# Spreading columns to rows with two fp32r matmuls of a high and a low part in place of one fp32 matmul, in a four-layer graph network kernel

## The chip, the cores and the metric

The kernel runs on one core of a Trainium2 chip. The metric is device microseconds (us) of one execution; lower is better. TensorE (PE in the profile) multiplies, VectorE (DVE), ScalarE (ACT) and GpSimd (POOL) work element by element, SyncE (SP) issues most DMAs.

## The reference, cut to what matters

There are 1250 nodes with 768 features and 20000 edges sorted by target. Four graph layers follow each other; each adds its result to its input and normalises. Layers 0 and 2 weigh edges by attention, layers 1 and 3 by degree.

```
def gat(x, src, dst, W, a_src, a_dst):         # layer 0: 4 heads of 512, then one of 768; layer 2: two of 768
    h = x @ W
    e = leaky_relu((h @ a_src)[src] + (h @ a_dst)[dst], 0.2)
    ex = exp(e - segment_max(e, dst)[dst])
    alpha = ex / segment_sum(ex, dst)[dst]
    return segment_sum(alpha[:, None] * h[src], dst)

def gcn(x, src, dst, W):                       # layer 1 once, layer 3 twice
    h = x @ W
    dinv = rsqrt(degree)
    return segment_sum(h[src] * (dinv[src] * dinv[dst])[:, None], dst)

for layer in (L0, L1, L2, L3):
    x = layernorm(x + layer(x))
```

## The kernel before, in words

**Dense form.** The edges are turned once into a 1250 by 1250 matrix of edge counts, kept in DRAM in 10 blocks of 125 source nodes. An attention layer makes, block by block, a tile of weights: source node on the 125 partitions, target node along the row. A sum over edges is then a matmul of that tile with `h`. All large matmuls run in fp32r, with every operand split into a high part (rounded to fp32r) and a low part (the remainder, rounded), in three passes (high by high, high by low, low by high).

**Stages.** `program` calls the same stages on every engine: `graph`, `turn_input` (x transposed), `head_scores`, then for each of the four heads of layer 0 `product` (x @ W of the head, line L1742), `across` (weights tile and sums with target nodes along the row, L1805, in NC1 = 3 chunks of 418 targets, 10 source blocks each) and `product_sum` (the head's part of the second GAT's product, L1658, while DVE finds the masked maxima of the next head, L1285). `fold` and `columns` prepare the second GAT of layer 0, `along` (L1872, targets on the partitions) sums it. Layers 1 to 3 use `product`, `across` and `along` again.

**What the change touches: columns that become rows.** Per-node scalars stand as columns: partition p, column t is node 125 t + p. The tile work needs them as rows copied to all partitions (`x_row`, `y_row`, `r_row`).
- PE's `row` (L1633, matmul at L1636) does it: for each of the 10 columns one fp32 matmul whose stationary operand is that column broadcast to 125 (or 128) columns and whose moving operand is the 125 by 125 identity `ident`. ACT's `row` (L898, L902) copies the three PSUM banks to SBUF. There are 19 such rows: 14 are x and y rows (`xcol`, `ycol`; hooks `x_mm`, `y_mm` in `product`, and `columns`), 3 are the source scores of heads 1 to 3 (in `product_sum`), one is the source score in `fold`, one is the degree row (`degree_mm`).
- PE's `row_of_sums` (L1789, L1793) does the same for the inverted weight sums, in four pieces of 105 columns; before it PE sums the tile's weights over partitions (L1827). It runs once per chunk in the five `across` with attention: 15 times.
- DVE makes the columns. `columns` (L1344 to L1352) forms `mcol`, `xcol`, `ycol`; `take_scores` (L1219) copies a head's scores; `weights_summed` (L1412, L1424 and L1426) adds eps to the sums and inverts them. Chained operations go through `link`, which increments a semaphore and waits for it.

**Order around the change.** Each engine runs its instructions in the written order; the engines meet at semaphores alone. Within `across`, DVE's steps of a chunk are three passes over a tile (L1377, L1384, L1391); the sums of the chunk before come in at step 2 (`SUMS_AT`), its scaled results at step 3 and 4 (L1436, L1444). At the end of a chunk PE waits for `r_ready` of DVE, issues `row_of_sums`, and goes on with the next chunk. In `fold`, DVE first waits for the head sums in DRAM (`sum_added`, a DMA), then copies `score_sum` to `score`; PE's source row read `score_sum` itself.

```
def row(n, k, col, parts, bank=5):                      # PE, L1633
    pe.wait_ge(row_ready, n["rows"] + k)
    for t in range(T):
        last = pe.matmul(ps[:parts, bank + t // 4, (t % 4) * P:(t % 4 + 1) * P],
                         col(t).broadcast_to([P, parts]), ident[:P, :P], start=True, stop=True)
    last.then_inc(row_mm, 1)
```

Of the kernel before, what the change touches and what calls it, by code (L numbers as in the profile page):

```python
# [27 lines left out]
ALU = mybir.AluOpType  # L28
# [6 lines left out]
P = 125  # L35
# [9 lines left out]
PIECE = 105  # L45
PIECES = (0, 105, 210, TW - 105)
# [39 lines left out]
def build(nc, x, src, dst, L0_W1, L0_a1s, L0_a1d, L0_b1, L0_W2, L0_a2s, L0_a2d, L0_b2, L1_W, L1_b,  # L86
# [9 lines left out]
    with ExitStack() as ctx:  # L96
# [43 lines left out]
        ident = at("ident", [128, 128], F32)  # L140
# [4 lines left out]
        s08 = at("s08", [P, T], F32)  # L145
        s02 = at("s02", [P, T], F32)
        pair_max = at("pair_max", [P, 2], F32)
        amax = at("amax", [P, T], F32)
        mcol = at("mcol", [P, T], F32)
        xcol = at("xcol", [P, T], F32)  # L150
        ycol = at("ycol", [P, T], F32)
        deg = at("deg", [P, T], F32)
        dinv = at("dinv", [P, T], F32)
        b_col = at("b_col", [128, HEADS * KH + 2 * KD], F32)
        rden = at("rden", [P, 2, 2], F32)
        rcol = at("rcol", [PIECE, len(PIECES)], F32)
        stats = at("stats", [P, 2, 2, 6], F32)
        mv = at("mv", [P, 2, 2], F32)
        rstd = at("rstd", [P, 2], F32)
        eps_col = at("eps_col", [P, 1], F32)  # L160
# [40 lines left out]
        def graph(name, shape, dt):  # L201
            size = mybir.dt.size(dt)
            for n in shape[1:]:
# [65 lines left out]
        r_mm, r_out = sem("r_mm"), sem("r_out")  # L269
# [16 lines left out]
        START = dict(wp=0, dot=0, av=0, q=T, sp=0, sc=1, rows=3, mp=T // 2, step=GRAPH_STEPS + 6, xy=1, tile=0, gat=0,  # L286
                     acc=0, c1=0, f1=0, den=0, elu=0, c2=0, y=T, ln=0, chunks=0, ml=T // 2)
        HEAD = dict(wp=KH // 2, dot=KH, av=1, q=2 * T, sp=T // 2, sc=0, rows=3, mp=T // 2,
                    step=6 + NC1, xy=1, tile=T * NC1, gat=T * NC1, acc=T * NC1, c1=NC1, f1=KH * NC1, den=NC1,
# [5 lines left out]
        def after_heads():  # L295

            n = {k: START[k] + HEAD[k] * HEADS for k in START}
            return dict(n, q=n["q"] - T, rows=n["rows"] - 3, mp=n["mp"] - T // 2, ml=n["ml"] - T // 2, step=n["step"] - 6, xy=n["xy"] - 1)
# [144 lines left out]
        def program(eng, do):  # L443
# [6 lines left out]
            def head(hd, more):  # L450
# [5 lines left out]
                         f1=n["f1"] + KH * NC1, elu=n["elu"] + KH * NC1, step=n["step"] + NC1)  # L456
                do.product_sum(before, n, hd, more)
                if more:
                    n = dict(n, q=n["q"] + T, rows=n["rows"] + 1, mp=n["mp"] + T // 2, ml=n["ml"] + T // 2, xy=n["xy"] + 1,
                             step=n["step"] + 6, sp=n["sp"] + T // 2)  # L460
                    do.product(n, KD, HID, "rows", None, hd + 1, None)

            with eng.Fori(0, HEADS - 1) as hd:
# [4 lines left out]
            n = dict(n, mp=n["mp"] + T // 2, step=n["step"] + 3, rows=n["rows"] + 1)  # L468
            do.columns(n)
            n = dict(n, xy=n["xy"] + 1, rows=n["rows"] + 2, step=n["step"] + 3)  # L470
# [13 lines left out]
                     f1=n["f1"] + KD * NC1)  # L484
# [189 lines left out]
        def _(pool):  # L674
# [4 lines left out]
            def graph():  # L679
                nc.gpsimd.memset(ident[:], 0.0).then_inc(graph_step, 1)  # L680
                nc.gpsimd.memset(ones[:], 1.0).then_inc(graph_step, 1)
                pool.wait_ge(graph_step, 2)
                nc.gpsimd.affine_select(out=ident[:], in_=ident[:], compare_op=ALU.not_equal, fill=1.0, base=0,
# [126 lines left out]
        def _(act):  # L810
# [276 lines left out]
        def _(dve):  # L1087
# [9 lines left out]
            def graph():  # L1097
# [79 lines left out]
                nc.vector.reciprocal(dinv[:], dinv[:]).then_inc(dinv_ready, 1)  # L1177
                assert chain[0] + T + 2 == GRAPH_STEPS, chain[0]
# [40 lines left out]
            def take_scores(n, hd):  # L1219

                link = chain_from(step, n["step"])
                link(nc.vector.tensor_copy(score[:], score8[:, :, ds(2 * hd, 2)]))
                source_columns(link)

            def product_sum(before, n, hd, more):
# [30 lines left out]
                def last_max():  # L1256
                    max_pair(T // 2 - 1)
                    columns(dict(n, mp=n["mp"] + T // 2, step=n["step"] + 3))
# [4 lines left out]
                             then=(lambda t, r: split_block(dict(n, q=n["q"] + T), KD, t, r)) if more else None)  # L1263

# [39 lines left out]
            def product(n, kb, width, beside, scale, hd, rest):  # L1304
# [29 lines left out]
                if beside == "scores":  # L1334
                    def last_max():
                        max_pair(T // 2 - 1)
                        columns(dict(n, mp=n["mp"] + T // 2, step=n["step"] + (2 if hd is None else 3)))
# [603 lines left out]
```

## Time and profile before

| | |
|---|---|
| time, median of 3 runs | 2256.91 us (2254.75 to 2265.63) |
| the profiled execution's own time | 2254.11 us |
| its span, first to last instruction | 2252.4 us |
| mean granted TensorE clock | 0.915 of full speed |
| busy: PE, DVE, ACT, POOL | 83%, 62%, 33%, 23% of the span |

The page gives for each engine its busy time; the groups of instructions by line say what they did and what ended the idle time before them ("<-"). PE appears twice: PE for MATMUL, PEld for LDWEIGHTS, the load of the stationary operand, which can run beside a matmul. One fp32 matmul of the program stands in the trace as two LDWEIGHTS and two MATMUL records, one fp32r matmul as one of each; the trace prints fp32r inputs of a matmul as f32. So 19 rows of 10 are 380 records of L1636, and 15 times 4 pieces are 120 of L1793.

### The profile page before, as it was taken

What the parts mean: (1) busy time and instruction counts of PE and PEld (TensorE: products, weight loads), DVE (VectorE), ACT (ScalarE), POOL (GpSimd) and SP (SyncE); (2) the same over time, 40 slices, a digit from 0 to 9 for tenths busy, and PEclk for the clock granted to TensorE, in tenths of its full rate; (3) what the DMA queues carried; (4) which work ended last, traced back from release to release, by engine and by line L of the source; (5) the groups of instructions that cost most, each with busy time, mean ns of one, the idle gap of its engine ahead of it and who ended that gap; (6) DMA issues with size and microseconds to landing.
All of it is one profiled execution on the core that took longest, in us unless ns stands there. A gap on an engine that the chain in (4) does not pass through costs nothing. (4 is left out here: it accounts for less than half of the span.)

```text
span 2252.4 us, 33209 instructions
## 1 busy us (share of the span) xinstructions
PE 1873.5 (83%) x9544; PEld 1692.2 (75%) x9544; DVE 1402.2 (62%) x2506; ACT 745.5 (33%) x1409; POOL 514.2 (23%) x387
## 2 busy tenths in 40 slices
PE   6775688977988797979649898998899998899995
PEld 4554367966887697869648897968797898899985
DVE  8998559754965695388467736544952487433344
ACT  0112234523542353235234422223331244333221
POOL 3222105221512242043241102300520021120012
PEclk9887689989999799989869998999899999999998
DMA  6112221341143115311632221411200222211023
GB/s 237 34 32 63 89 81 48 76 96 45 44 97 64 57 36 124 65 39 41 137 114 81 71 68 56 132 54 54 58 20 25 69 83 77 66 41 34 26 76 98
DMA packets 107106, 158.17 MB, mean 70 GB/s; under 512 B 46553, under 2 KB 69213, under 8 KB 105985
## 3 DMA queue, kind: packets, MB, share of 16 engines
q1 hardware_dynamic: 96801, 119.59, 17.4%
q0 software_dynamic: 10208, 37.43, 7.8%
q8 instruction: 43, 0.70, 0.1%
q14 instruction: 54, 0.44, 0.1%
HBM read 115.42 MB, written 41.58 MB: 70 GB/s over the span
## 5 line engine op out<-in xcount | busy, mean ns | idle before, releaser
L1805 PE MATMUL ps<-p_hi,h_hi 125*128 125x418 f32 x840 | 295.2, 380 | 89.3 <-DVE p_lo L1391 51.3
L1742 PE MATMUL ps<-w_hi,ys_hi 128*125 128x384 f32 (+1 forms) x840 | 306.7, 365 | 26.9 <-ACT ys_hi L910 14.9
L1742 PE MATMUL ps<-w_lo,ys_hi 128*125 128x384 f32 (+1 forms) x840 | 303.7, 362 | 0.0
L1742 PE MATMUL ps<-w_hi,ys_lo 128*125 128x384 f32 (+1 forms) x840 | 303.2, 361 | 0.0
L1805 PE MATMUL ps<-p_hi,h_lo 125*128 125x418 f32 x840 | 286.0, 370 | 0.0
L1872 PE MATMUL ps<-h_hi,p_hi 125*125 125x384 f32 (+1 forms) x800 | 203.3, 357 | 62.3 <-DVE p_lo L1391 53.5
L1805 PEld LDWEIGHTS ps<-p_hi,h_hi 125*128 125x128 f32 x840 | 168.1, 200 | 108.8 <-DVE p_lo L1391 57.5
L1805 PE MATMUL ps<-p_lo,h_hi 125*128 125x418 f32 x660 | 245.7, 372 | 0.0
L981 ACT ACTIVATE tb<-tb,s 125x418 f32<-125x418 f32 (+1 forms) x250 | 144.7, 587 | 222.1 <-DVE tb L1377 221.2
L1384 DVE SCALAR_TENSOR_TENSOR tb<-tb,c_in 125x418 f32<-125x418 f32 (+1 forms) x250 | 183.8, 735 | 48.6 <-ACT tb L981 38.4
L1377 DVE SCALAR_TENSOR_TENSOR tb<-x_row,s,y_row 125x418 f32<-125x418 f32 (+3 forms) x250 | 194.2, 784 | 25.2 <-ACT y_row L902 15.2
L758 POOL TENSOR_TENSOR acc<-acc,tb 125x418 f32<-125x418 f32 x135 | 164.8, 1221 | 179.9 <-DVE tb L1384 178.3
L1872 PEld LDWEIGHTS ps<-h_hi,p_hi 125*125 125x125 f32 x800 | 146.1, 194 | 79.4 <-DVE p_lo L1391 44.4
L1872 PE MATMUL ps<-h_lo,p_hi 125*125 125x384 f32 (+1 forms) x800 | 197.1, 349 | 0.0
L1742 PEld LDWEIGHTS ps<-w_hi,ys_hi 128*125 128x125 f32 x840 | 160.3, 191 | 44.7 <-issue 23.7
L1569 PE MATMUL ps<-oh_src,oh_dst 125*125 125x416 bf16 (+1 forms) x600 | 136.9, 389 | 48.0 <-DVE oh_dst L1143 47.5
L1805 PEld LDWEIGHTS ps<-p_hi,h_lo 125*128 125x128 f32 x840 | 168.6, 201 | 4.1 <-issue 0.2
L1742 PEld LDWEIGHTS ps<-w_hi,ys_lo 128*125 128x125 f32 x840 | 159.8, 190 | 11.9
L1742 PEld LDWEIGHTS ps<-w_lo,ys_hi 128*125 128x125 f32 x840 | 160.4, 191 | 11.0
L1325 DVE SCALAR_TENSOR_TENSOR h_lo<-ps,h_hi 125x512 f32 (+3 forms) x60 | 46.8, 780 | 192.6 <-ACT h_hi L932 192.0
L1569 PEld LDWEIGHTS ps<-oh_src,oh_dst 125*125 125x125 bf16 x600 | 89.8, 157 | 92.4 <-DVE oh_dst L1143 62.1
L992 ACT ACTIVATE p_hi<-tb 125x418 fp32r<-125x418 f32 (+1 forms) x250 | 122.1, 488 | 105.9 <-DVE tb L1384 75.5
(159 smaller groups left out, 3290.5 us busy)
## 6 DMA issues: line engine op xcount, KB each, us to landing
c_in<-counts_dram SPq DMA_DIRECT2D x180, 102.1 KB
mask_in<-masks_dram SPq DMA_DIRECT2D x60, 305.2 KB
ws<-in_L_gnn_W_dram SPq DMA_DIRECT2D x46, 384.0 KB, 3.4
heads_dram<-add POOLq DMA_DIRECT2D x40, 375.0 KB, 5.1
c_in<-counts_dram SPq DMA_DIRECT2D x200, 61.0 KB
y_dram<-ev POOLq DMA_DIRECT2D x30, 375.0 KB, 4.5
ev<-y_dram SPq DMA_DIRECT2D x30, 375.0 KB
ev<-in_x_dram SPq DMA_DIRECT2D x20, 375.0 KB
```

Source lines behind the costliest of these rows:

```text
L758: nc.gpsimd.tensor_tensor(acc[:], acc[:], tb[:, s % RING, :], ALU.add).then_inc(acc_done, 1)
L981: nc.scalar.activation(tb[:, s % RING, 0:width], tb[:, s % RING, 0:width], ACT.Exp, bias=s02[:, s:s + 1]).then_inc(e_ready, 1)
L992: nc.scalar.activation(p_hi[:, s % RING, 0:width], tile, ACT.Copy).then_inc(p_high, 1)
L1325: nc.vector.scalar_tensor_tensor(out=h_block(h_lo, width, t), in0=ps_block(product_bank(r, beside == "rows"), width), scalar=1.0 if scale ...
L1377: nc.vector.scalar_tensor_tensor(out=tb[:, s % RING, 0:width], in0=x_row[:P, ds(off, width)], scalar=s08[:, s:s + 1], in1=y_row[:, ds(off, ...
L1384: nc.vector.scalar_tensor_tensor(out=tb[:, s % RING, 0:width], in0=tb[:, s % RING, 0:width], scalar=1.0, in1=c_in[:, s % RING, 0:width], o ...
L1569: last = pe.matmul(ps[:P, 3 * r + k, 0:w], oh_dst[:, slot, :], oh_src[:, slot, o:o + w], start=start, stop=stop)
L1742: last = pe.matmul(ps[:P, product_bank(r, with_rows) + j, 0:bw], (ys_hi, ys_lo)[a][:, r, k, :], w[b][:, o:o + bw], start=(k == 0 and m == ...
L1805: last = pe.matmul(ps[:, first_bank(fb, c) + f, 0:TW], h_view((h_hi, h_lo)[a], width)[:, s, f * 128:(f + 1) * 128], (p_hi, p_lo)[b][:, s % ...
L1872: last = pe.matmul(ps[:P, bank + 2 * r + j, 0:w], (p_hi, p_lo)[a][:, s % RING, r * P:(r + 1) * P], h_view((h_hi, h_lo)[b], D)[:, s, j * HA ...
```

## The change

Every column that is spread gets a high part (a copy to fp32r, which rounds) and a low part (the column minus the high part, in fp32r). PE then issues, for each column, two fp32r matmuls that accumulate into the same PSUM place, in place of one fp32 matmul. The identity is held as fp32r. A row's pieces become 126 columns wide (`RW`), of which ACT copies 125 of each; the pieces of the sums become 106 wide and overlap. DVE gets the splits as new linked operations: two for the source scores (`source_parts`), two for x and y together (in `columns`, where `ycol` becomes a link too), two for the degree at the end of `graph`, two for each inverted sum, whose chain now counts on a semaphore of its own (`r_step`). PE's source rows wait for the low part (`step` + 3 in place of + 1; in `fold` a new wait). The score rows of `scores_mm` (L1699) stay in fp32.

```diff
-PIECE = 105
-PIECES = (0, 105, 210, TW - 105)
+PIECE = 106
+PIECES = (0, 104, 208, TW - 106)
+RW = P + 1
...
             def row(dest, parts, n, k, bank=5):
                 act.wait_ge(row_mm, n["rows"] + k + 1)
                 for j in range(3):
-                    w = min(4, T - 4 * j) * P
-                    last = nc.scalar.activation(dest[:parts, 4 * P * j:4 * P * j + w], ps[:parts, bank + j, 0:w], ACT.Copy)
+                    k = min(4, T - 4 * j)
+                    last = nc.scalar.activation(dest[:parts, 4 * P * j:4 * P * j + k * P].rearrange("p (k q) -> p k q", q=P),
+                                                ps[:parts, bank + j, 0:k * RW].rearrange("p (k q) -> p k q", q=RW)[:, :, 0:P], ACT.Copy)
...
                 nc.vector.reciprocal(dinv[:], dinv[:]).then_inc(dinv_ready, 1)
+                dve.wait_ge(dinv_ready, 1)
+                nc.vector.tensor_copy(degrow[0][:], dinv[:]).then_inc(dinv_ready, 1)
+                dve.wait_ge(dinv_ready, 2)
+                nc.vector.tensor_tensor(degrow[1][:], dinv[:], degrow[0][:].bitcast(F32), ALU.subtract).then_inc(dinv_ready, 1)
...
                 link(nc.vector.tensor_copy(score[:], score8[:, :, ds(2 * hd, 2)]))
+                source_parts(link)
                 source_columns(link)
...
+            def source_parts(link):
+                link(nc.vector.tensor_copy(srcrow[0][:], score[:, :, 0]))
+                link(nc.vector.tensor_tensor(srcrow[1][:], score[:, :, 0], srcrow[0][:].bitcast(F32), ALU.subtract))
...
-                nc.vector.scalar_tensor_tensor(out=ycol[:], in0=score[:, :, 1], scalar=SLOPE, in1=mcol[:],
-                                               op0=ALU.mult, op1=ALU.subtract).then_inc(xy_ready, 1)
+                link(nc.vector.scalar_tensor_tensor(out=ycol, in0=score[:, :, 1], scalar=SLOPE, in1=mcol[:],
+                                                    op0=ALU.mult, op1=ALU.subtract))
+                link(nc.vector.tensor_copy(xyrow[0][:], xycol[:]))
+                nc.vector.tensor_tensor(xyrow[1][:], xycol[:], xyrow[0][:].bitcast(F32), ALU.subtract).then_inc(xy_ready, 1)
...
                 link(nc.vector.tensor_copy(score[:], score_sum[:]))
+                source_parts(link)
                 source_columns(link)
...
-                nc.vector.reciprocal(rcol[:], total).then_inc(r_ready, 1)
+                link(nc.vector.reciprocal(rcol[:], total))
+                link(nc.vector.tensor_copy(rrow[0][:], rcol[:]))
+                nc.vector.tensor_tensor(rrow[1][:], rcol[:], rrow[0][:].bitcast(F32), ALU.subtract).then_inc(r_ready, 1)
...
-            def row(n, k, col, parts, bank=5):
+            def row(n, k, cols, parts, bank=5):
+
                 pe.wait_ge(row_ready, n["rows"] + k)
                 for t in range(T):
-                    last = pe.matmul(ps[:parts, bank + t // 4, (t % 4) * P:(t % 4 + 1) * P],
-                                     col(t).broadcast_to([P, parts]), ident[:P, :P], start=True, stop=True)
+                    for i in range(2):
+                        last = pe.matmul(ps[:parts, bank + t // 4, (t % 4) * RW:(t % 4 + 1) * RW],
+                                         cols[i][:, t:t + 1].broadcast_to([P, parts]), ident_r[:P, :RW], start=(i == 0), stop=(i == 1))
                 last.then_inc(row_mm, 1)
...
                     pe.wait_ge(ev_scaled, n["f1"] + 1)
-                    pe.wait_ge(step, n["step"] + 1)
+                    pe.wait_ge(step, n["step"] + 3)
                     source_row(n, 0)
...
             def fold(n):
                 pe.wait_ge(score_ready, n["sc"])
                 banks_free(n)
-                row(n, 0, lambda t: score_sum[:, t, 0:1], P)
+                pe.wait_ge(step, n["step"] + 3)
+                row(n, 0, srcrow, P)
...
                     for j, o in enumerate(PIECES):
-                        last = pe.matmul(ps[:, sum_bank(fb, c), o:o + PIECE], rcol[:, j:j + 1].broadcast_to([PIECE, 128]),
-                                         ident[:PIECE, :PIECE], start=True, stop=True)
+                        for i in range(2):
+                            last = pe.matmul(ps[:, sum_bank(fb, c), o:o + PIECE], rrow[i][:, j:j + 1].broadcast_to([PIECE, 128]),
+                                             ident_r[:PIECE, :PIECE], start=(i == 0), stop=(i == 1))
```

**The order at DVE, inverted sums.** DVE in `across` of a head, the sums of the chunk before; `rcol` is the inverted sum, `rrow` its parts. Before:

```order
L1424 TENSOR_SCALAR rcol<-ps 105x4
L1186 ISA
L1426 RECIPROCAL rcol<-rcol 105x4
L1374 REGISTER_ALU
L1377 SCALAR_TENSOR_TENSOR tb<-x_row,s_73,y_row 125x418
```

and with the change:

```order
L1435 TENSOR_SCALAR rcol<-ps 106x4
L1189 ISA
L1437 RECIPROCAL rcol<-rcol 106x4
L1189 REGISTER_ALU
L1438 CAST rrow_hi<-rcol 106x4
L1189 REGISTER_ALU
L1439 TENSOR_TENSOR rrow_lo<-rcol,rrow_hi 106x4
L1385 REGISTER_ALU
L1388 SCALAR_TENSOR_TENSOR tb<-x_row,columns__73,y_row 125x418
```

Two operations, each behind the wait of a link, now stand between the reciprocal and the next tile pass.

**The order at PE, `fold` and `columns`.** PE's three rows ahead of the second GAT of layer 0, with the semaphores that each waits for; `parts__74` holds all high and low parts. Before:

```order
L1636 MATMUL ps<-ident,score_sum 125x125 [waits gemm_dve,ev_scaled,gemm_act,r_out,score_ready,agg2_read,row_ready,xt_ready]
L1636 MATMUL ps<-ident,score_sum 125x125 x9
L1636 MATMUL ps<-ident,xcol 125x125 [waits xy_ready,ones_set,row_ready,fold_low,fold_high]
L1636 MATMUL ps<-ident,xcol 125x125 x9
L1636 MATMUL ps<-ident,ycol 125x125 [waits row_ready]
L1636 MATMUL ps<-ident,ycol 125x125 x9
```

and with the change:

```order
L1651 MATMUL ps<-ident,parts__74 125x126 [waits ev_scaled,gemm_dve,r_out,gemm_act,agg2_read,score_ready,step,row_ready,xt_ready]
L1651 MATMUL ps<-ident,parts__74 125x126 x19
L1651 MATMUL ps<-ident,parts__74 125x126 [waits xy_ready,ones_set,row_ready,fold_low,fold_high]
L1651 MATMUL ps<-ident,parts__74 125x126 x19
L1651 MATMUL ps<-ident,parts__74 125x126 [waits row_ready]
L1651 MATMUL ps<-ident,parts__74 125x126 x19
```

The order of the rows stays; each has 20 matmuls in place of 10, and the first now waits for `step` of DVE too.

**The order at DVE, `fold`.** DVE at the start of `fold`, behind its wait for the head sums; `columns__73` holds `s08` and the other small columns. Before:

```order
L1360 MEMSET h_hi 125x10x2
L1361 MEMSET h_lo 125x10x2
L1362 COPY score<-score_sum 125x20
L1266 TENSOR_SCALAR s_73<-score 125x10
L1267 TENSOR_SCALAR s_74<-score 125x10
```

and with the change:

```order
L1370 MEMSET h_hi 125x10x2
L1371 MEMSET h_lo 125x10x2
L1372 COPY score<-score_sum 125x20
L1270 CAST parts__74<-score 125x10
L1271 TENSOR_TENSOR parts__74<-score,parts__74 125x10
L1274 TENSOR_SCALAR columns__73<-score 125x10
L1275 TENSOR_SCALAR columns__73<-score 125x10
```

The subtraction of L1271 is what PE's first row of `fold` waits for.

## Rows read from the trace of the kernel before

**Rows 1.** Timeline, PE: start, length, instruction, records, [idle before it].

```profile
320.23 2.35 PE L1636 MATMUL ps<-ident,ycol 125*125 125x125 f32 x20
...
1979.33 2.39 PE L1636 MATMUL ps<-ident,dinv 125*128 125x125 f32 x20
...
372.03 0.87 PE L1827 MATMUL ps<-ones,acc 125*105 125x1 f32 x8 [0.49 <-issue]
...
423.74 0.35 PE L1805 MATMUL ps<-p_lo,h_hi 125*128 125x418 f32 x1
423.93 0.35 PE L1805 MATMUL ps<-p_hi,h_lo 125*128 125x418 f32 x1
...
1146.06 4.53 PE L1636 MATMUL ps<-ident,xcol 125*125 125x125 f32 x20 [37.42 <-POOL h_lo L801]
```

**Rows 2.** Single lines, weight loads and one matmul: ns shortest/median/longest, first and last start, form.

```profile
L1636 PEld LDWEIGHTS ps<-ident,ycol x140: 183/188/189, 320.0 to 1782.6; 125*125 125x125 f32 x140
L1636 PE MATMUL ps<-ident,ycol x140: 270/273/371, 320.2 to 1782.7; 125*125 125x125 f32 x140
...
L1742 PEld LDWEIGHTS ps<-w_hi,ys_hi x840: 183/185/328, 270.3 to 2148.3; 128*125 128x125 f32 x168
...
L1681 PEld LDWEIGHTS ps<-XT,wa x108: 80/85/133, 249.9 to 1716.5; 128*2 128x2 f32 x72, 128*8 128x8 f32 x36
...
L1569 PEld LDWEIGHTS ps<-oh_src,oh_dst x600: 132/137/232, 12.9 to 201.4; 125*125 125x125 bf16 x150
```

**Rows 3.** Timeline of DVE and PE, end of columns; last, who waited for L1351.

```profile
309.16 0.17 DVE L1350 TENSOR_TENSOR xcol<-score,mcol 125x10 f32<-125x10 f32 x1
309.36 0.17 DVE L1351 SCALAR_TENSOR_TENSOR ycol<-score,mcol 125x10 f32<-125x10 f32 x1
309.58 2.45 PE L1636 MATMUL ps<-ident,xcol 125*125 125x125 f32 x20 [0.45 <-DVE ycol L1351]
...
  PE ps L1636: 1.2, 3
```

**Rows 4.** Windows (one chunk), timeline at its end, who waited for L1426.

```profile
376.50:401.80 25.30, 25.05 (x139) 24.04 (x138) 24.88 (x39) 15.35 (x28) 10.89 (x10) 1.00 0.16 39
...
400.51 0.18 DVE L1426 RECIPROCAL rcol<-rcol 105x4 f32<-105x4 f32 x1
400.90 1.11 PE L1793 MATMUL ps<-ident,rcol 105*128 105x105 f32 x8
...
  PEld ps L1793: 1.9, 4
```

**Rows 5.** Timeline, source row of head 1; then the group of L1658.

```profile
431.51 0.17 DVE L1222 COPY score<-score 125x20 f32 x1
...
437.12 2.35 PE L1636 MATMUL ps<-ident,score 125*125 125x125 f32 x20
...
L1658 PE MATMUL ps<-w_hi,ys_hi 128*125 128x384 f32 x160 | 60.3, 377 | 43.1 <-issue 43.0
```

**Rows 6.** Timeline of fold, all engines.

```profile
1106.22 2.42 PE L1636 MATMUL ps<-ident,score_sum 125*125 125x125 f32 x20 [1.23 <-DVE add L1233]
1108.74 1.34 ACT L902 ACTIVATE x_row<-ps 125x500 f32<-125x500 f32 x3 [3.22 <-PE ps L1636]
1111.35 0.18 DVE L1362 COPY score<-score_sum 125x20 f32<-125x20 f32 x1
1112.23 1.46 DVE L1285 CUSTOM_DVE_ANT_0 junk<-x_row,masks_all 125x1250 bf16<-125x1250 f32 x1 [0.29 <-DVE s L1267]
1116.43 0.84 ACT L974 ACTIVATE h_hi<-ev 125x768 fp32r<-125x768 f32 x1 [6.36 <-DMA ev<-heads_dram]
1140.70 0.17 DVE L1351 SCALAR_TENSOR_TENSOR ycol<-score,mcol 125x10 f32<-125x10 f32 x1
```

**Rows 7.** Timeline, PE after an idle time; windows just behind it (PEclk is third from last).

```profile
1162.13 0.98 PE L1872 MATMUL ps<-h_hi,p_hi 125*125 125x384 f32 x2 [7.61 <-DVE p_lo L1391]
...
1162.20:1166.00 3.80, 3.80 (x12) 3.80 (x13) 3.80 (x6) 2.94 (x6) 3.03 (x2) 0.50 0.10 29
```

More of the change, by code:

```diff
@@ L144, in build @@
         score_sum = at("score_sum", [P, T, 2], F32)
[L145 to L153, printed above, removed]
+        columns_ = at("columns_", [P, 8, T], F32)
+        s08, s02, amax, mcol, xcol, ycol, deg, dinv = (columns_[:, i, :] for i in range(8))
+        xycol = columns_[:, 4:6, :]
+        parts_ = at("parts_", [P, 8, T], F32R)
+        xyrow, srcrow, degrow = (parts_[:, 0:2, :], parts_[:, 2:4, :]), (parts_[:, 4, :], parts_[:, 5, :]), (parts_[:, 6, :], parts_[:, 7, :])
+        few = at("few", [P, 16], F32)
+        pair_max, rstd, eps_col = few[:, 0:2], few[:, 2:4], few[:, 4:5]
+        rden, mv = (few[:, o:o + 4].rearrange("p (a b) -> p a b", a=2) for o in (8, 12))
         b_col = at("b_col", [128, HEADS * KH + 2 * KD], F32)
-        rden = at("rden", [P, 2, 2], F32)
         rcol = at("rcol", [PIECE, len(PIECES)], F32)
+        rrow = [at(f"rrow_{part}", [PIECE, len(PIECES)], F32R) for part in ("hi", "lo")]
         stats = at("stats", [P, 2, 2, 6], F32)
-        mv = at("mv", [P, 2, 2], F32)
-        rstd = at("rstd", [P, 2], F32)
-        eps_col = at("eps_col", [P, 1], F32)
         params = at("params", [1, 4], I32)
@@ L1257, in last_max @@
                     max_pair(T // 2 - 1)
-                    columns(dict(n, mp=n["mp"] + T // 2, step=n["step"] + 3))
+                    columns(dict(n, mp=n["mp"] + T // 2, step=n["step"] + 5))
                 blocks_ahead(dve, lambda t, r: split_block(n, KH, t, r), finish, started,
@@ L1336, in last_max @@
                         max_pair(T // 2 - 1)
-                        columns(dict(n, mp=n["mp"] + T // 2, step=n["step"] + (2 if hd is None else 3)))
+                        columns(dict(n, mp=n["mp"] + T // 2, step=n["step"] + (2 if hd is None else 5)))
                     assert T // 2 == 2 * 2 + 1
@@ L1754, in x_mm @@
                     pe.wait_ge(xy_ready, n["xy"] + k)
-                    row(n, k, lambda t: xcol[:, t:t + 1], P, bank)
+                    row(n, k, xy_parts(0), P, bank)
                 def y_mm():
-                    row(n, k + 1, lambda t: ycol[:, t:t + 1], P, bank)
+                    row(n, k + 1, xy_parts(1), P, bank)
                 def degree_mm():
                     pe.wait_ge(agg2_read, 2 * n["c2"] + 1)
-                    row(n, 0, lambda t: dinv[:, t:t + 1], 128, 0)
+                    pe.wait_ge(dinv_ready, 3)
+                    row(n, 0, degrow, 128, 0)
                 hooks = {"rows": {1: x_mm, 3: y_mm}, "scores": {3: x_mm, 4: y_mm}, "degree": {3: degree_mm},
@@ L1771, in columns @@
                 pe.wait_ge(xy_ready, n["xy"] + 1)
-                row(n, 0, lambda t: xcol[:, t:t + 1], P)
-                row(n, 1, lambda t: ycol[:, t:t + 1], P)
+                row(n, 0, xy_parts(0), P)
+                row(n, 1, xy_parts(1), P)
             def fold(n):
```

35 lines of the change are left out of this document (19 added, 16 removed).

## The prediction

> **What bounds the kernel now.** I read the busy shares first (the table above): PE 83% and DVE 62%, so neither is the limit everywhere, and the change has to be priced place by place. Then the timeline around each of the 19 spread rows and 15 rows of sums, to see PE's pace in them; then the list of weight loads, to see what sets that pace; then the waits on each side of DVE's small operations.
>
> PE's pace in a spread row is the main question. A row of 20 records takes 2.35 us [rows 1]; the last record alone is 0.27 us long [rows 2], so the starts are (2.35 - 0.27) / 19 = 0.109 us apart. The reader should see that this is not set by the moving columns. The degree row has the same 125 moving columns and 128 stationary ones in place of 125, and is slower: (2.39 - 0.27) / 19 = 0.112 us. The sums over partitions (L1827) move a single column through 105 stationary ones and still take 0.87 us for 8 records [rows 1], some 0.09 us each once the last one's latency of about 0.2 us is off. So a record waits for its stationary operand. The list of weight loads says the same: 125 fp32 columns take 188 ns, 2 to 8 columns 85 ns [rows 2], which is (188 - 85) / 123 = 0.84 ns for each further column, or 105 ns for 125.
>
> The same list prices the fp32r load, since the large products load fp32r: 125 columns take 185 ns [rows 2], as long as in fp32. Only the bf16 load of the one-hot products is shorter, 137 ns. And fp32r moves its columns fast: 418 of them in 0.19 us from start to start [rows 1], 0.45 ns each, so 126 need 57 ns, well below the 105 of the load. Loads run beside matmuls in both forms: in the products with 418 columns a load of some 0.19 us hides in a pace of 0.19 us.
>
> **The change part by part.**
>
> *PE.* Before, a column costs one fp32 matmul: two loads and two matmul records, 2 x 0.109 us. After, it costs two fp32r matmuls: again two loads of the same 125 columns and two records. If the load sets the pace, a record stays at 0.109 us and a row at 2.2 us: PE gains nothing, in the 380 records of the rows or in the 120 of the sums. Bounds for an fp32r record with so few moving columns, a form that this trace does not show: from below 57 + 5 = 62 ns (its columns at the fp32r rate, and the 5 ns by which the 109 exceed the 105 of the load); from above 218 ns, the whole fp32 matmul that it replaces. I take 109, because the row nearest to it is the fp32 record with the same stationary operand, and the fp32r load is as long as that one's. By the Trainium skill's page "FP8 and Floating Point Precision", section "TensorE Precision Notes", a true fp32 matmul makes four passes through the array; by that rule alone two single-pass matmuls would be half of it, as an estimate 19.6 us less over the 19 rows. The one-column matmuls speak against it here.
>
> What PE does gain is the tail: a row's last record moves 126 columns in 57 ns in place of some 105, so ACT may start about 0.05 us sooner. Over some ten places where ACT's copy is waited for that is -0.5 us.
>
> *DVE, inverted sums.* A linked small operation starts 0.20 us after the one before (309.16 and 309.36 [rows 3]). Two more make 0.40 us for each of 15 sums. In the chunks of the four heads DVE is the limit, or as good as: 24.88 of 25.30 us busy in one, beside PE with 25.05 [rows 4]. Its other work there queues behind the added operations. So in a head the sums of the first two chunks, which DVE takes in the second and third, cost 0.40 us each. At the second one PE also stands directly behind the reciprocal (its end 400.69, PE at 400.90); the list of who waited for it shows 4 such cases among 15, one for each head [rows 4]. That is the same 0.40 us, not another one. The last chunk's sums come when DVE has no tiles left, and those of layer 2 lie where PE is the limit and does not wait for the reciprocal: nothing. 8 x 0.40 = +3.2 us; bounds 0 and 15 x 0.40 = 6.0.
>
> *DVE, x and y.* `xy_ready` comes two operations later, 0.40 us. In the three products with scores PE already waits for `ycol` there (0.45 us in the first; 1.2 us in 3 cases [rows 3]), so all of it is added: +1.2 us. In heads 1 to 3 `columns` runs in `product_sum` and the x row follows a block of the next product later; PE is not in the list of those waiting there. Upper bound for all seven 2.8 us.
>
> *DVE, source scores and degree.* In `product_sum` DVE copies the scores at 431.51 and PE comes to the row at 437.12 without having idled [rows 5]: 0.40 us more hide in over 5 us, three times. These three rows are themselves followed by PE's idle time in the same stage (43.1 us over the four heads [rows 5]), so PE's price in them counts little either way; 16 rows are left that PE's price would touch. The splits of head 0, in the first product, are followed by DVE's wait for that product's first block, and those of the degree lie beside PE's wait for the input's DMAs. If these covers were gone: 5 x 0.40 = 2.0 us.
>
> *`fold`.* Here the order matters. Before, PE made the source row straight from `score_sum`, at 1106.22, while DVE still waited for a DMA; DVE's copy came at 1111.35 [rows 6]. Now the row waits for DVE's copy and two splits: 1111.35 + 3 x 0.20 = some 1112.0. PE's last matmul ended at 1106.22 - 1.23 = 1104.99, so it will have idled for 7.0 us; behind an idle time of 7.61 us the granted clock was 0.50, which is the 1.2 GHz level [rows 7]. At that level a row takes 4.53 us [rows 1]. PE's row then ends at 1116.5, ACT's copy of 1.34 us [rows 6] at 1117.9, and DVE's first masked maximum starts 5.7 us later than at 1112.23. `ycol`, which ended at 1140.87, comes at 1146.6, with its split at 1147.0. PE waited for GpSimd's low parts until 1146.06 [rows 1] anyway. What is late next is therefore DVE, by 1.0 us; at full clock (row 2.35 us) it would be 1144.9, and nothing. ACT's first conversion waits for the copy too, 1117.9 for 1116.43, but that chain is paced by its DMAs [rows 6]. I take +1.0 us, bounds 0 and 2.
>
> *ACT.* The copy reads 4 pieces of 125 out of 126; I take its length as unchanged. The wider pieces of the sums add one column: nothing.
>
> Sum: 3.2 + 1.2 + 1.0 - 0.5 = **+4.9 us**. The profiled execution took 2254.1 us, 2.8 below the median of the runs shown. That gives 2259.0 on its own time and 2261.8 on the median; I say **2260**, +0.2%. About 0.5% (11.3 us) is what a measurement of this kernel can tell from no change.
>
> **The rivals.**
>
> *A, slower: fp32r is slow with few moving columns.* Place: all 16 rows on PE's path and the sums. Nothing in the trace has fewer than 384 moving fp32r columns, so nothing excludes it; for it speaks only that gap, against it that the pace of 418 columns leaves no room for a large fixed cost. At the upper bound of 218 ns a row is 20 x 0.109 = 2.2 us longer, 16 rows 35 us, and the sums 15 x 8 x 0.112 = 13 us at most: 2295 to 2308. It decides from about 15 ns more per record on (16 x 20 + 120 = 440 records for the 6.4 us that lie between +4.9 and the 0.5%).
>
> *B, faster: the passes set the pace, not the load.* If a record falls to 62 ns, 16 rows gain 320 x 0.047 = 15 us and the sums up to 120 x 0.05 = 6: 2239 to 2245. Against it stand the one-column matmuls and the 185 ns of the fp32r load; for it, that in an fp32 record load and columns are about equally long, so that I separate them by small differences. It is also the case in which the change does what its words suggest; in my forecast PE's work is not shortened at all.
>
> *C, all added operations show.* 6.0 + 2.8 + 2.0 + 2.0 = 12.8 us on the median: 2270. It is the upper end of the forecast's own range, not a case with a mechanism of its own.
>
> **How the numbers follow.** Forecast 0.80, A 0.12, B 0.08. The forecast's own range is 2252 (all hidden, tails gained) to 2270. Alone it holds barely 8 in 10, so the range reaches down over most of B: 2240 to 2271; A is left out. Faster by over 0.5%: B, and hardly anything else, 0.08. Slower by over 0.5%: A and the far end of the forecast (0.06), 0.18. Same: 0.74.
>
> **What would show it.** In the profile after: 20 records in each row, at 0.109 us from start to start, with weight loads of about 185 ns; PE's busy time in the rows about as before. Two more DVE operations after each reciprocal, PE about 0.4 us later behind it in the second chunk of each head; PE's wait for DVE before the x row 0.4 us longer in three products. In `fold`, PE's source row at about 1112 from the same origin plus what came before, at half clock, and the x row of `columns` released by DVE in place of GpSimd. Records at 60 to 80 ns would make the prediction wrong toward B, records above 124 ns toward A.

## The result and the profile after

The changed kernel took 2280.25 us (median of 7 runs, 2269.96 to 2282.24) and the kernel before 2254.75 us in the same job (7 runs, 2250.22 to 2268.62): a ratio of 1.0091, interval 1.0059 to 1.0123, so slower by 0.9%. The forecast was 2260, its range 2240 to 2271; it was wrong. In two later jobs the ratio was 1.0071 (1.0050 to 1.0093) and 1.0057 (1.0039 to 1.0076). Over all jobs the changed kernel's 25 runs have a median of 2277.6 us and 118 of the kernel before one of 2261.6: the changed kernel scatters by 0.7% and the kernel before by 1.3%, and this scatter turned out to be part of the story.

The profiled execution after took 2275.81 us, with a span of 2274.1 us at a clock of 0.915, where before it was 2252.4 at 0.915. These are differences between the two traces, stretch by stretch, by the starts of TensorE's rows and sums:

| Stretch | before, us | after, us | more |
|---|---|---|---|
| start to the first x row | 309.58 | 312.37 | 2.8 |
| first to third sums, heads 0 to 3, added up | 207.75 | 210.53 | 2.8 |
| source row to x row in the sums' product, head 1 | 64.98 | 71.86 | 6.9 |
| the same, head 2 | 64.93 | 64.40 | -0.5 |
| the same, head 3 | 64.64 | 71.31 | 6.7 |
| `fold`: DVE's copy to the first product along | 50.79 | 53.16 | 2.4 |
| all the rest of the span | | | 0.6 |

Two heads carry 13.6 of the 21.7 us, in a stage to which the prediction gave nothing.

**TensorE's rows.** The rows of `row`'s line after, its weight load and its matmul (ns shortest, median and longest), then a row of 20 columns and the degree row in the timeline of PE:

```profile
L1651 PEld LDWEIGHTS ps<-ident,parts__74 x380: 182/189/333, 312.4 to 2002.5; 125*125 125x125 f32 x180, 125*128 125x128 f32 x10
L1651 PE MATMUL ps<-ident,parts__74 x380: 220/272/466, 312.4 to 2002.5; 125*125 125x126 f32 x180, 125*128 125x126 f32 x10
```

```profile
1569.75 2.30 PE L1651 MATMUL ps<-ident,parts__74 125*125 125x126 f32 x20
...
2000.47 2.35 PE L1651 MATMUL ps<-ident,parts__74 125*128 125x126 f32 x20
```

A load takes 189 ns, a matmul 272 ns, and 20 records still make a row: (2.30 - 0.27) / 19 = 0.107 us from start to start, against 0.109 [rows 1, 2]. The degree row, with 128 stationary columns, is again slower than that: (2.35 - 0.27) / 19 = 0.109 us. TensorE gained nothing.

**Sums, second chunk of head 0.** The timeline of DVE and PE:

```profile
403.61 0.18 DVE L1437 RECIPROCAL rcol<-rcol 106x4 f32<-106x4 f32 x1
...
403.82 0.49 DVE L1438 CAST rrow_hi<-rcol 106x4 fp32r<-106x4 f32 x1
404.35 0.17 DVE L1439 TENSOR_TENSOR rrow_lo<-rcol,rrow_hi 106x4 fp32r<-106x4 f32 x1
...
404.56 0.32 PE L1814 MATMUL ps<-ident,rrow_hi 106*128 106x106 f32 x1 [0.71 <-DVE rrow_lo L1439]
```

Two more operations stand ahead of PE; it now waits 0.71 us for the low part, where it stood directly behind the reciprocal [rows 4]. The high part takes 0.49 us here, not 0.17, so the low part ends 0.73 us behind the reciprocal.

**x and y.** The last columns of the first product, then the x rows of the two products of layer 2, in the timelines of DVE and PE:

```profile
311.92 0.18 DVE L1361 CAST parts__74<-columns__73 125x20 fp32r<-125x20 f32 x1
312.13 0.18 DVE L1362 TENSOR_TENSOR parts__74<-columns__73,parts__74 125x20 fp32r<-125x20 f32 x1
...
312.37 2.40 PE L1651 MATMUL ps<-ident,parts__74 125*125 125x126 f32 x20 [2.32 <-DVE parts__74 L1362]
...
1554.80 2.40 PE L1651 MATMUL ps<-ident,parts__74 125*125 125x126 f32 x20 [1.13 <-DVE parts__74 L1362]
...
1788.90 2.40 PE L1651 MATMUL ps<-ident,parts__74 125*125 125x126 f32 x20 [0.96 <-DVE parts__74 L1362]
```

Together these three waits are 4.4 us, against 1.2 [rows 3]: far more than 3 x 0.4.

**`fold`.** The timeline, all engines:

```profile
1130.70 0.18 DVE L1372 COPY score<-score_sum 125x20 f32<-125x20 f32 x1
...
1131.54 4.43 PE L1651 MATMUL ps<-ident,parts__74 125*125 125x126 f32 x20 [7.22 <-DVE columns__73 L1274]
1136.07 1.34 ACT L900 ACTIVATE x_row<-ps 125x500 f32<-125x500 f32 x3 [11.22 <-PE ps L1651]
...
1137.78 1.46 DVE L1293 CUSTOM_DVE_ANT_0 junk<-x_row,masks_all 125x1250 bf16<-125x1250 f32 x1 [6.08 <-ACT x_row L900]
...
1165.09 2.49 DVE L1293 CUSTOM_DVE_ANT_0 junk<-x_row,masks_all 125x1250 bf16<-125x1250 f32 x1 [0.23 <-DVE few L1293]
...
1169.28 4.43 PE L1651 MATMUL ps<-ident,parts__74 125*125 125x126 f32 x20 [33.31 <-DVE parts__74 L1362]
1175.20 4.46 PE L1651 MATMUL ps<-ident,parts__74 125*125 125x126 f32 x20 [1.49 <-ACT x_row L900]
```

The source row is late and at half clock, as forecast, and the x row is released by DVE in place of GpSimd [rows 1, 6]. New is a y row of 4.46 us. And six of the ten masked maxima take 2.5 to 2.9 us in place of 1.46, beside GpSimd's low parts; before, four took 2.7 to 3.0 us.

**The sums' product, head 1.** After, in the timelines of POOL, DVE and PE, GpSimd's low parts of the next W1 (`split_w1`, L720), the seventh masked maximum (L1293) and two blocks of the sums' product (L1676):

```profile
471.00 7.30 POOL L720 TENSOR_TENSOR w_lo<-w_in,w_hi 128x1024 fp32r<-128x1024 f32 x3
...
471.20 8.43 DVE L1293 CUSTOM_DVE_ANT_0 junk<-x_row,mask_in 125x1250 bf16<-125x1250 f32 x1 [1.46 <-DMA mask_in<-masks_dram]
...
482.63 0.65 PE L1676 MATMUL ps<-w_hi,ys_hi 128*125 128x384 f32 x1 [8.82 <-issue]
...
492.58 0.65 PE L1676 MATMUL ps<-w_hi,ys_hi 128*125 128x384 f32 x1 [4.08 <-DVE ys_lo L1306]
```

And in the kernel before:

```profile
467.71 1.46 DVE L1285 CUSTOM_DVE_ANT_0 junk<-x_row,mask_in 125x1250 bf16<-125x1250 f32 x1 [0.75 <-DMA mask_in<-masks_dram]
...
468.34 9.12 POOL L722 TENSOR_TENSOR w_lo<-w_in,w_hi 128x1024 fp32r<-128x1024 f32 x3
...
471.07 1.66 DVE L1285 CUSTOM_DVE_ANT_0 junk<-x_row,mask_in 125x1250 bf16<-125x1250 f32 x1 [1.89 <-DMA mask_in<-masks_dram]
...
472.88 2.07 DVE L1289 COPY amax<-pair_max 125x2 f32 x1
...
477.84 0.65 PE L1658 MATMUL ps<-w_hi,ys_hi 128*125 128x384 f32 x1 [7.32 <-issue]
```

Before, the maximum came 0.63 us ahead of GpSimd and took 1.46 us. After, it came 0.20 us behind and took 8.43 us, until all three low parts were done. DVE makes the block's low parts (`ys_lo`) behind its maxima, so TensorE then idled 8.82 us. But before it idled 7.32 us at the same place: there DVE's next small operations took long beside GpSimd's low parts, a copy 2.07 us where it takes 0.17 in other blocks. The larger loss comes a block later. After, two of the maxima that follow wait over 2 us each for their masks, and TensorE idles another 4.08 us for `ys_lo`, a wait that the kernel before does not have. Head 3 shows the same with 8.25 us, head 2 does not.

By the Trainium skill, page "SBUF — State Buffer", section "Who interferes with whom", a VectorE instruction with two SBUF inputs contends with a GpSimd instruction that reads SBUF, and the one issued first keeps the port for the whole instruction. The trace agrees that the later one is blocked, but for three GpSimd instructions, not for one.

### The profile page after: what moved, and what is told of

Its sections match the earlier page's. It is cut to its first block and busy times, and to the rows that moved or that the text cites. A ratio compares the mean times of both kernels' runs of the same rounds, so it can differ in the third digit from the quotient of the medians.

```text
span 2274.1 us, 33322 instructions
## 1 busy us (share of the span) xinstructions
PE 1871.9 (82%) x9544; PEld 1690.1 (74%) x9544; DVE 1418.1 (62%) x2562; ACT 744.9 (33%) x1409; POOL 516.4 (23%) x387
## 5 line engine op out<-in xcount | busy, mean ns | idle before, releaser
L1760 PE MATMUL ps<-w_hi,ys_hi 128*125 128x384 f32 (+1 forms) x840 | 304.1, 362 | 30.2 <-ACT ys_hi L909 15.4
L980 ACT ACTIVATE tb<-tb,columns__73 125x418 f32<-125x418 f32 (+1 forms) x250 | 144.7, 587 | 233.8 <-DVE tb L1388 233.2
L1388 DVE SCALAR_TENSOR_TENSOR tb<-x_row,columns__73,y_row 125x418 f32<-125x418 f32 (+3 forms) x250 | 195.7, 790 | 22.0 <-ACT y_row L900 12.2
L1395 DVE SCALAR_TENSOR_TENSOR tb<-tb,c_in 125x418 f32<-125x418 f32 (+1 forms) x250 | 174.1, 696 | 47.0 <-ACT tb L980 37.5
L1676 PE MATMUL ps<-w_hi,ys_hi 128*125 128x384 f32 (+1 forms) x320 | 115.8, 362 | 54.4 <-issue 45.6
```

Of the source, the lines that this page charges most:

```text
L980: nc.scalar.activation(tb[:, s % RING, 0:width], tb[:, s % RING, 0:width], ACT.Exp, bias=s02[:, s:s + 1]).then_inc(e_ready, 1)
L1388: nc.vector.scalar_tensor_tensor(out=tb[:, s % RING, 0:width], in0=x_row[:P, ds(off, width)], scalar=s08[:, s:s + 1], in1=y_row[:, ds(off, ...
L1395: nc.vector.scalar_tensor_tensor(out=tb[:, s % RING, 0:width], in0=tb[:, s % RING, 0:width], scalar=1.0, in1=c_in[:, s % RING, 0:width], o ...
L1676: last = pe.matmul(ps[:P, 4 + 2 * r + j, 0:w], (ys_hi, ys_lo)[a][:, r, k, :], w2[b][:, k, o:o + w], start=(k == 0 and m == 0), stop=(k == ...
L1760: last = pe.matmul(ps[:P, product_bank(r, with_rows) + j, 0:bw], (ys_hi, ys_lo)[a][:, r, k, :], w[b][:, o:o + bw], start=(k == 0 and m == ...
```

## The experiments

**Theory 1**: a maximum that meets GpSimd's three low parts just behind their start is held, some 7 us each time, and this is the loss. **Theory 2**: the added operations themselves are the loss. **Theory 3**: the fp32r matmuls are.

| Run | median, us (lowest to highest) | ratio to before, interval | held maxima in its profile |
|---|---|---|---|
| e1 | 2269.57 (2264.13 to 2276.70) | 1.0028, 1.0007 to 1.0049 | 0 of 3 |
| e2 | 2257.57 (2252.07 to 2260.22) | 0.9980, 0.9961 to 1.0000 | 0 of 3 |
| e3 | 2274.34 (2266.93 to 2286.19) | 1.0055, 1.0033 to 1.0078 | 2 of 3 |
| e4 | 2275.12 (2267.04 to 2281.94) | 1.0054, 1.0032 to 1.0076 | 1 of 3 |
| e5 | 2268.77 (2262.99 to 2271.22) | 1.0029, 1.0012 to 1.0046 | 0 of 3 |
| e6 | 2264.83 (2261.10 to 2271.31) | 1.0012, 0.9993 to 1.0031 | 0 of 3 |
| e7 | 2263.95 (2258.33 to 2268.40) | 1.0011, 0.9995 to 1.0027 | 0 of 3 |
| e8 | 2276.95 (2273.59 to 2284.67) | 1.0071, 1.0050 to 1.0093 | 2 of 3 |
| e9 | 2259.78 (2255.46 to 2263.83) | 0.9978, 0.9959 to 0.9996 | 0 of 3 |
| e10 | 2262.49 (2253.67 to 2272.30) | 1.0001, 0.9980 to 1.0023 | 1 of 3 |
| e11 | 2277.27 (2271.47 to 2285.13) | 1.0057, 1.0039 to 1.0076 | 2 of 3 |
| e12 | 2265.83 (2256.73 to 2274.99) | 1.0013, 0.9992 to 1.0034 | 3 of 3 |

Each has 12 runs (e8 has 6). A maximum counts as held when it takes over 5 us. e1 to e4, e5 to e8 and e9 to e12 shared a job each; the kernel before had medians of 2260.20, 2260.21 and 2262.51 us there.

**e1 and e2, GpSimd held back, in the changed kernel and in the one before.**

```diff
 def split_w1(hd, after=None):
     for k in range(W1_PIECES):
         pool.wait_ge(w1_high, W1_PIECES * hd + k + 1)
+        if after is not None:
+            pool.wait_ge(maxed, after + k)
...
-{3: lambda: split_w1(hd + 1)}
+{3: lambda: split_w1(hd + 1, 2 * n["mp"] + 9)}
```

> The changed kernel, with GpSimd's three low parts of W1 in the sums' product held back: the first until the seventh masked maximum of the head has ended, the second and the third until the eighth and the ninth. Theory 1 (a masked maximum that starts just behind the first of three back-to-back low parts is held through all of them, some 7 us for each such head, two heads in the profile after and none before): no masked maximum longer than about 4.5 us, and 14 to 21 us less than the changed kernel, 2255 to 2264 us, nearly the same in every run. Theory 2 (the added operations themselves cost the 25 us, wherever GpSimd stands): no change, 2270 to 2283 us.

> The kernel before with the same hold on GpSimd. Theory 1: 2248 to 2258 us, with no run at 2265 or above, since two of its seven runs (2265.6 and 2268.6) would be those with collisions. The distance to the changed kernel with the same hold is then what the added operations cost by themselves: 4.9 us by the prediction, 5 to 8 by what the trace after shows outside the two collisions. Theory 2: about 2255 us, so 20 us or more below the changed kernel with the same hold.

In e1, timelines of POOL and DVE, the three low parts stand apart, and a maximum that meets one waits for that one only (2.30 us):

```profile
475.15 2.37 POOL L722 TENSOR_TENSOR w_lo<-w_in,w_hi 128x1024 fp32r<-128x1024 f32 x1 [1.02 <-DVE few L1295]
478.93 2.34 POOL L722 TENSOR_TENSOR w_lo<-w_in,w_hi 128x1024 fp32r<-128x1024 f32 x1 [1.40 <-DVE few L1295]
...
476.54 2.30 DVE L1295 CUSTOM_DVE_ANT_0 junk<-x_row,mask_in 125x1250 bf16<-125x1250 f32 x1 [1.47 <-DMA mask_in<-masks_dram]
```

The stage took 65.0 to 65.5 us in all six heads. e2 came as theory 1 had it: nothing above 2260.22, while the kernel before reached 2273.89 in the same job. e1 did not: 2269.57 lies above its 2255 to 2264. Holding is worth 7 to 11 us of the changed kernel's medians (2276.95 to 2280.25, in other jobs), and 12.0 us are left between the two kernels without it. So both theories have a part, and the direct part is more than twice the forecast.

**e3, the meeting forced in the kernel before.**

```diff
 def max_pair(j):
+    if isinstance(j, int) and j == 3:
+        dve.wait_ge(w1_high, W1_PIECES * (hd + 1) + 2)
...
-{1: last_chunk, 3: last_max}
+{1: last_chunk, 2: lambda: None, 3: last_max}
```

> The kernel before, with VectorE's seventh masked maximum of heads 0 to 2 (those whose sums' product splits the next W1) held until ScalarE has the second high part of W1, so that it starts about 0.9 us behind GpSimd's first low part. Theory 1: a maximum of about 8 us in each of three heads and 14 to 21 us more, 2268 to 2278 us. If being late by itself is all that counts, and not the overlap: at most 3 x 1.6 us (the wait for ScalarE), so up to 2262 us.

The timelines of DVE and POOL: the first of these heads, then the second.

```profile
471.74 7.07 DVE L1287 CUSTOM_DVE_ANT_0 junk<-x_row,mask_in 125x1250 bf16<-125x1250 f32 x1 [2.82 <-ACT w_hi L863]
...
690.26 2.46 DVE L1287 CUSTOM_DVE_ANT_0 junk<-x_row,mask_in 125x1250 bf16<-125x1250 f32 x1 [2.83 <-ACT w_hi L863]
...
688.93 9.51 POOL L722 TENSOR_TENSOR w_lo<-w_in,w_hi 128x1024 fp32r<-128x1024 f32 x3
```

The kernel before, with nothing of the change in it, loses 14.1 us. But one of the three was let in after the first low part, though it too came 1.33 us behind GpSimd's start: to meet GpSimd's first low part is not always enough.

**e4, TensorE's form undone, VectorE's parts kept** (rows and sums by one fp32 matmul for each column; the parts are made and not used).

> The changed kernel with every part that VectorE makes, but TensorE spreads the unsplit columns with one fp32 matmul each, as before; the parts are not used. The prediction's step (the weight load sets the pace in either form): rows and sums as long as in the changed kernel, 2270 to 2283 us by its runs. If the lost time lay in the fp32r matmuls: 2262 us or less, with shorter rows. Theory 1 allows any number of collisions, so the time may move in steps of some 7 us; the number of masked maxima over 5 us is read beside it.

2275.1 against the changed kernel's 2277 to 2280, inside their scatter. Theory 3 falls. From an x or y row's start to the next matmul it is 2.10 us here at full clock, 2.13 in fp32r.

**e5, e6, e7: one part undone at a time, with GpSimd held back as in e1.** The core of each:

```diff
-pe.wait_ge(step, n["step"] + 3)
-row(n, 0, srcrow, P)
+row(n, 0, [score_sum[:, :, 0]], P)
...
-link(nc.vector.reciprocal(rcol[:], total))
-link(nc.vector.tensor_copy(rrow[0][:], rcol[:]))
-nc.vector.tensor_tensor(rrow[1][:], rcol[:], rrow[0][:].bitcast(F32), ALU.subtract).then_inc(r_ready, 1)
+nc.vector.reciprocal(rcol[:], total).then_inc(r_ready, 1)
...
-link(nc.vector.tensor_copy(xyrow[0][:], xycol[:]))
-nc.vector.tensor_tensor(xyrow[1][:], xycol[:], xyrow[0][:].bitcast(F32), ALU.subtract).then_inc(xy_ready, 1)
```

> The changed kernel with the hold on GpSimd (as in the first run), and in the fold the source row spread as before: one fp32 matmul for each column straight from the sums, no wait for VectorE's copy and parts. From that run's trace the fold costs 2.5 us (53.2 us from VectorE's copy to the first product along, 50.7 in the kernel before with the hold): the row comes 5 us sooner, VectorE's ten masked maxima lie otherwise beside GpSimd's low parts, and the y row is no longer at half clock. So 50.7 us again in that stretch and 2 to 3 us less in all. By the prediction's step it is 1.0 us; if the late row only fills TensorE's idle time, 0.

The stretch fell from 53.16 to 51.76 us, not to 50.7. The source row came early again, but the x row, released by GpSimd's low part, came 35.6 us behind the copy, against 34.7 in e2, and the y row stayed at half clock (4.46 us). The median fell by 0.8, the mean from 2269.9 to 2267.5.

> The changed kernel with the hold on GpSimd, and the inverted sums as before: no parts on VectorE, one fp32 matmul for each column. Prediction: 8 x 0.40 = 3.2 us, seen as the third chunk of each head starting 0.75 to 0.8 us sooner against the first than in the first run; 3 us less in all, and nothing in layer 2's sums. Rival: all 15 sums on the path, 6 us. If TensorE's fp32r form of these sums helped, less than 3.

The medians differ by 4.7 us. First to third sums fell from 52.80, 52.77, 52.51 and 52.35 us to 51.97, 52.03, 52.01 and 51.71: 2.7 us. Layer 2 was not nothing: there TensorE waits behind each of the first two sums for DVE's scaled chunk, and in the profiles with the parts that wait is some 0.3 us longer (3.53 to 3.58 at the first, against 3.25 to 3.30). Timeline of PE, before and then after:

```profile
1624.13 0.46 PE L1805 MATMUL ps<-p_hi,h_hi 125*128 125x418 f32 x1 [3.30 <-DVE ev L1436]
```

```profile
1646.39 0.72 PE L1826 MATMUL ps<-p_hi,h_hi 125*128 125x418 f32 x1 [3.58 <-DVE ev L1449]
```

> The changed kernel with the hold on GpSimd, and x and y as before: no parts on VectorE, xy_ready two operations sooner, one fp32 matmul for each column. By the prediction's step 3 x 0.40 = 1.2 us less. By the first run's trace more, since TensorE's idle time ahead of the x row is 0.4 to 0.9 us shorter in each of the three products, and the half clock behind it, which cost 1.3 and 1.5 us in two of them, is gone: 3 to 5 us less. The waits ahead of the three x rows should be below 2.3, 0.8 and 0.8 us, and the way from x row to y row 10.65, 14.95 and 14.95 us.

5.6 us between the medians. The waits ahead of the x rows were 2.12, 0.45 and 0.67 us against 3.07, 1.45 and 1.19 in e1: 2.5 us. The half clock behind the first x row was there all the same (12.25 us to the y row), so that part of the expectation missed.

**e8 and e11, the changed kernel again; e12, the kernel before again.**

> The changed kernel itself once more, for the spread of its runs. Theory 1: its times fall into groups, one for each number of heads in which a masked maximum is held (none: 2262 to 2269 us, one: 2269 to 2276, two: 2276 to 2283), and more of them have one than of the kernel before, where 12 of 35 runs lay above 2265 and 23 below 2262.3. The profiled run's time should lie in the group that its own trace shows. If holding is as rare as in the kernel before, two thirds of the runs lie below 2269.

> The changed kernel once more, for its spread: by the earlier runs a median of 2277 to 2280 us with one or two held maxima in the profile, above 2270 in nearly every run. The clock's return behind the idle time in the sums' product decides by theory 1: where it comes up to about 26 us behind the start of the source row, the maximum is held; where it comes after 27 us, it is not.

> The kernel before once more, for its own spread and a second profile: a median of about 2260 us, a third of the runs above 2265. By theory 1 the profiled run has as many held maxima as its time lies above 2252 to 2260 in steps of some 7 us, with the clock's return at up to about 26 us for a held one and after 27 us for one that is not. The x row of the first product should wait some 2 us, as in three kernels with fp32 columns, not the 0.45 us of the first profile.

The groups of 7 us do not stand apart; the scatter within one is as wide. e8 had two held maxima in an execution of 2274.72 us, below the 2276 expected. e12's median was 2265.83 us, with half of its runs above 2265, more than expected. But its profile settled the main point: in this execution of the kernel before, at 2274.99 us, all three heads were held. Timelines of POOL and DVE:

```profile
468.99 7.31 POOL L722 TENSOR_TENSOR w_lo<-w_in,w_hi 128x1024 fp32r<-128x1024 f32 x3
...
469.17 8.46 DVE L1285 CUSTOM_DVE_ANT_0 junk<-x_row,mask_in 125x1250 bf16<-125x1250 f32 x1 [1.44 <-DMA mask_in<-masks_dram]
...
687.44 8.33 DVE L1285 CUSTOM_DVE_ANT_0 junk<-x_row,mask_in 125x1250 bf16<-125x1250 f32 x1 [1.57 <-DMA mask_in<-masks_dram]
...
905.32 8.36 DVE L1285 CUSTOM_DVE_ANT_0 junk<-x_row,mask_in 125x1250 bf16<-125x1250 f32 x1 [1.55 <-DMA mask_in<-masks_dram]
```

So holding was there before the change; the first profile merely had none. In seven profiles, 21 heads, GpSimd was neither held back nor the meeting forced. In the 11 with a held maximum the stretch from source row to x row took 69.0 to 72.3 us, in the 10 others 64.4 to 65.3. TensorE's idle time behind the maximum was 8.8 to 9.2 us against 7.1 to 7.7, and only the 11 had one of 2.5 to 4.1 us a block later. What separates them is who came first: the held maxima started from 0.19 us ahead of GpSimd's first low part to 0.44 us behind it, the others 0.20 to 0.86 us ahead.

What goes with GpSimd's start is TensorE's clock. Ahead of the block that releases ScalarE's high parts of W1, and so GpSimd, TensorE idles 5.3 to 6.3 us and its clock falls to half; the sooner it returns, the sooner GpSimd starts, as a tendency over the 21 heads. No run changed the clock by itself. Windows from that block's start in head 1 (PEclk is third from last), before:

```profile
459.30:461.30 2.00, 2.00 (x6) 2.00 (x7) 1.99 (x4) 0.00 (x0) 0.75 (x1) 0.50 0.24 80
461.30:463.30 2.00, 2.00 (x8) 2.00 (x8) 0.00 (x0) 0.00 (x0) 0.10 (x1) 0.50 0.84 148
463.30:465.30 2.00, 2.00 (x9) 2.00 (x8) 1.71 (x4) 0.00 (x0) 0.00 (x0) 0.65 0.80 156
```

After:

```profile
462.40:464.40 2.00, 2.00 (x6) 2.00 (x7) 1.75 (x2) 0.00 (x0) 0.77 (x1) 0.50 0.31 103
464.40:466.40 2.00, 2.00 (x11) 2.00 (x11) 0.24 (x2) 0.00 (x0) 0.07 (x1) 0.79 0.86 140
466.40:468.40 2.00, 1.75 (x10) 1.43 (x8) 1.64 (x3) 0.21 (x1) 0.00 (x0) 1.00 0.76 147
```

In the same seven profiles the clock was back up to 25.9 us behind the source row's start in 9 heads, all 9 of them held, and later than 26.3 us in 12, of which 2 were.

**e9 and e10: only the heads' source scores and the degree row left as changed**, with and without the hold on GpSimd (the edits of e5, e6 and e7 together).

> The changed kernel with the hold on GpSimd and sums, x and y, and the fold's row as before; of the change only the source scores of the heads and the degree row are left as two fp32r matmuls with parts. The prediction gave these nothing, behind cover: as the kernel before with the hold, 2254 to 2260 us. If the parts of the source scores or the longer code cost something by themselves: 2262 us or more.

> The same without the hold on GpSimd. If the heads' source row in its fp32r form moves the clock's return and so lets GpSimd come first more often: more held maxima than in the kernel before, a mean some 4 us or more above the run with the hold, and times up to 2275. If the row has no part in it: as the kernel before in the same job, a median of about 2260 us.

2259.78 and 2262.49, beside 2262.51 for the kernel before: these parts show no cost, and nothing shows that the heads' fp32r source row brings holding about. e1 and e9 ran in different jobs, so each is taken against the kernel before in its own: e1 is 9.4 us above, e9 2.7 below. The three undone parts are thus 12.1 us together, all of the 12.0 between e1 and e2, which lies 2.6 below.

## Why the prediction was wrong

What failed are three terms of the sum that were too small (x and y, `fold`, the sums of layer 2), and the base: the sums' product was given nothing, on one execution in which no maximum was held.

- **TensorE's pace, no gain: right.** 0.107 us in a row, loads of 189 ns; rivals A and B fall with it. By the four passes of the Trainium skill's page "FP8 and Floating Point Precision", section "TensorE Precision Notes", cited in the prediction, the rows would have been halved. The trace differs in this form, where loads set the pace.
- **Tails, -0.5: not seen.** A row ends 0.05 us sooner (2.30 for 2.35) but the next matmul starts 0.03 us later; no run isolates it.
- **Sums in the heads, 3.2: right** at 2.8 (the traces before and after) and 2.7 (e1 to e6). **In layer 2, 0: wrong.** I took it that PE "does not wait for the reciprocal" there. It does not, but it waits 3.30 us for the scaling that comes two operations later: 2 x 0.28 us.
- **x and y, 1.2: too small.** The step assumed the wait seen in the first profile, plus 0.40. Means over the seven profiles with the parts and the seven without are 2.80, 1.12 and 1.00 us against 1.89, 0.55 and 0.64: 1.8 us. And the way from x row to y row is 2.2 us longer in sum in the same profiles, since the clock falls behind that wait more often: in 11 of 21 cases with the parts, 2 of 21 without. The wait's length alone does not decide it: the clock fell behind 0.69 us in e6 and did not behind 2.32 us in the first profile after. In e1, windows just behind the x row's end:

```profile
316.00:318.00 2.00, 2.00 (x5) 1.54 (x6) 0.50 (x1) 1.34 (x3) 0.00 (x0) 0.50 0.03 8
318.00:320.00 2.00, 2.00 (x8) 1.58 (x7) 0.00 (x0) 0.00 (x0) 0.00 (x0) 0.81 0.00 0
```

- **Source scores and degree, 0: right** (e9 beside e2).
- **`fold`, 1.0: right in kind, too small** at 2.4, outside its bound of 2. What was late next was DVE, as said. But I moved its ten maxima as a block of fixed length. From the first's start to the end of the copy behind the last they took 30.0 us, not 27.8: in their new place they meet GpSimd's low parts more often, and these take 1.8 to 2.8 us there, before 1.5 to 1.9. The x row came 3.9 us later behind DVE's copy than before, of which 1.4 us were won back between the y row and the first product, although the y row ran at half clock.
- **The sum, 4.9**: the same terms measure 2.8 + 0.6 + 4.0 + 2.4 = 9.8 us in the traces. Between the medians of e1 and e2 it is 12.0. Rival C had the size (12.8), for reasons of another kind.
- **The base.** The sum was made on an execution without a held maximum, and I never asked how that came about. Without holding the two kernels stand at 2269.6 and 2257.6. Holding adds 7.6 us to the changed kernel's mean (25 runs, less e1) and 5.2 to the other's (118 runs, less e2). The rest I put down to the draw of two sets of seven runs: 2254.75 is 6.9 below the median of all runs of that kernel, 2280.25 is 2.7 above.

The likeliest account of the 25.5 us is thus 12.0 of direct cost, about 2.4 of holding (7.6 - 5.2) and about 9.6 of chance in the medians (6.9 + 2.7); the terms come from different sets of runs, by means and by medians, so they need not add up exactly. The part of chance is argued from these sets, not shown. Theory 1 explains the first pair of profiles (13.6 of 21.7 us) and not the pair of kernels.

**Open:** whether the change makes holding more frequent (7.6 against 5.2 us, and 2 of 3 heads in each of three profiles against 0 and 3 of 3, decide nothing); what decides at which moment the clock falls in the idle time; why one of e3's maxima was let in; and some 2 us between the traces' 9.8 and the medians' 12.0.

The version with GpSimd held back and none of the change (e2) has the lowest median: 0.9980 of the kernel before (0.9961 to 1.0000); its slowest run, 2260.22 us, is at that kernel's median in the same job. e9 does as well against its own job (0.9978).

## What to carry to other kernels

Two fp32r matmuls were no faster here than one fp32 matmul. So, where the stationary operand's load sets the pace, price the load first, then ask who makes the parts, for these were paid on VectorE ahead of a waiting TensorE. Two cheap operations can cost more than their length where they lengthen an idle time behind which the clock may fall, or move a series of operations beside another engine's. And before two single profiles are compared, each instruction that takes several times its usual time should be looked for in both: it may belong to the execution, not to the kernel.

## What the runs showed that I had not expected

- A VectorE instruction of 1.46 us can be held for three GpSimd instructions in a row: 8.07 to 8.82 us in 11 heads. When GpSimd's three are separated, the longest is 3.1 us.
- TensorE's clock varies between executions of one kernel: the same idle time of 5.3 to 6.3 us was followed by a return to full clock 24.7 to 28.0 us behind the same instruction (21 heads). Who came first, VectorE or GpSimd, by 0.2 us, then decided over 4 to 8 us.
- The first profile's wait of 0.45 us ahead of the x row [rows 3] was the exception: in the six other profiles without the parts it was 1.98 to 2.19 us.
